# Cross attention over eight cores: the last key's share added after the gather, norms ahead of the K split, and a key maximum found by TensorE and VectorE

### What is the reference?

```python
# cross attention, 16 heads of 16; context (64, 257, 256)
q = heads(layernorm(x) @ Wq.T + bq) / sqrt(16)
k, v = heads(ctx @ Wk.T + bk), heads(ctx @ Wv.T + bv)
x = x + merge(softmax(q @ k.T) @ v) @ Wo.T + bo
# linear attention: 64 features a head; stab of the keys is one maximum over all tokens and heads
dd = data_n @ proj.T
stab = max(dd, axis=-1) if is_query else max(dd)
feature = ratio * (exp(dd - diag - stab) + 1e-4)
```

### What was edited?

Each partition keeps, multiplies and gathers the last key's V row of its own head alone: the loaded row has 68 columns instead of 272, GpSimd writes its product into an extra slot of `o_sum`, VectorE copies the product with V out of PSUM instead of adding to it, the gather DMAs bring both parts (each twice the bytes, in two pieces), and `divide` adds them once a tile. The two normalisations stand in front of the K split, and so before the division. The key maximum over the partitions is found by a transpose on TensorE, a reduction on VectorE, a product with a row of ones on TensorE and a copy on VectorE, ahead of the last query logs; of the 45 dummy transposes that keep TensorE active, 6 stand before it and 24 behind it.

```diff
-WARM_TURNS_DRAIN = (8, 12, 6, 45)
+WARM_TURNS_DRAIN = (8, 12, 6, 6, 24)
...
-        v_last_rows = sb("xa_v_last_rows", [P, BPT, HEADS, VALUE_COLS])
-        last_part = sb("xa_last_part", [P, 2, GROUPS, GROUP_HEADS, VALUE_COLS])
-        o_sum = sb("xa_o_sum", [P, SUM_SLOTS, GROUP_HEADS, GROUPS, VALUE_COLS])
-        o_raw = sb("xa_o_raw", [P, 2, GROUP_HEADS, GROUPS, VALUE_COLS])
+        v_last_rows = sb("xa_v_last_rows", [P, BPT, GROUPS, VALUE_COLS])
+        LAST_PART = GROUP_HEADS
+        o_sum = sb("xa_o_sum", [P, SUM_SLOTS, GROUP_HEADS + 1, GROUPS, VALUE_COLS])
+        o_raw = sb("xa_o_raw", [P, 2, 2, GROUP_HEADS, GROUPS, VALUE_COLS])
...
+        turned_max, spread_max = kbank[0][:, 0:P], kbank[0][:, P:P + 1]
...
+        def wait_gathered(engine, n):
+            if n >= SUM_SLOTS:
+                engine.wait_ge(o_gathered[(n - SUM_SLOTS) % BPT], 16 * GROUP_HEADS * ((n - SUM_SLOTS) // BPT + 1))
...
             def load_row(n):
                 if n >= BPT:
                     sp.wait_ge(last_weighed, n - BPT + 1)
-                sp.dma_start(v_last_rows[:, n % BPT].rearrange("p h d -> p (h d)"), g.v_last_dram[n:n + 1, :].partition_broadcast(P)).then_inc(row_loaded[n % BPT], 16)
+                sp.dma_start(v_last_rows[:, n % BPT].rearrange("p g d -> p (g d)"),
+                             g.v_last_dram[n].unsqueeze(1).to_broadcast([GROUP_HEADS, SEQ, GROUPS * VALUE_COLS])).then_inc(row_loaded[n % BPT], 16)
...
                 sp.wait_ge(o_summed, n + 1)
+                sp.wait_ge(last_weighed, n + 1)
                 for j in range(GROUP_HEADS):
-                    sp.dma_start(o_raw[SEQ * b:SEQ * (b + 1), t % 2, j], o_sum[SEQ * j:SEQ * (j + 1), n % SUM_SLOTS, j]).then_inc(o_gathered[b], 16)
+                    both = slice(j, LAST_PART + 1, LAST_PART - j)
+                    sp.dma_start(o_raw[SEQ * b:SEQ * (b + 1), t % 2, :, j], o_sum[SEQ * j:SEQ * (j + 1), n % SUM_SLOTS, both]).then_inc(o_gathered[b], 16)
...
             def weigh_last(n):
                 pool.wait_ge(row_loaded[n % BPT], 16 * (n // BPT + 1))
                 pool.wait_ge(probs_ready, GROUPS * (n + 1))
-                if n >= 2:
-                    pool.wait_ge(o_summed, n - 1)
-                wide = [P, GROUPS, GROUP_HEADS * VALUE_COLS]
-                nc.gpsimd.tensor_tensor(last_part[:, n % 2].rearrange("p g j d -> p g (j d)"), v_last_rows[:, n % BPT].rearrange("p (g j) d -> p g (j d)", g=GROUPS),
-                                        probs[:, n % 2, :, KEYS - 1:KEYS].to_broadcast(wide), ALU.mult).then_inc(last_weighed, 1)
+                wait_gathered(pool, n)
+                nc.gpsimd.tensor_tensor(o_sum[:, n % SUM_SLOTS, LAST_PART], v_last_rows[:, n % BPT],
+                                        probs[:, n % 2, :, KEYS - 1:KEYS].to_broadcast([P, GROUPS, VALUE_COLS]), ALU.mult).then_inc(last_weighed, 1)
...
-            pool.wait_ge(k_max_ready, 1)
-            nc.gpsimd.partition_all_reduce(g.k_max_every[:, :], g.k_max[:, :], P, bass.bass_isa.ReduceOp.max).then_inc(k_max_reduced, 1)
-            pool.wait_ge(k_max_reduced, 1)
-            nc.gpsimd.tensor_scalar(g.neg_k_max[:, :], g.k_max_every[:, :], -1.0, None, ALU.mult).then_inc(k_max_negated, 1)
...
-            def sum_heads(n):
+            def copy_heads(n):
                 dve.wait_ge(o_ready, n + 1)
-                dve.wait_ge(last_weighed, n + 1)
-                if n >= SUM_SLOTS:
-                    dve.wait_ge(o_gathered[(n - SUM_SLOTS) % BPT], 16 * GROUP_HEADS * ((n - SUM_SLOTS) // BPT + 1))
-                nc.vector.tensor_tensor(o_sum[:, n % SUM_SLOTS].rearrange("p j g d -> p g j d"), heads_out, last_part[:, n % 2], ALU.add).then_inc(o_summed, 1)
+                wait_gathered(dve, n)
+                nc.vector.tensor_copy(o_sum[:, n % SUM_SLOTS, 0:LAST_PART].rearrange("p j g d -> p g j d"), heads_out).then_inc(o_summed, 1)
...
-                nc.vector.reciprocal(inv_sum[:, :, :], o_raw[:, t % 2, :, :, HEAD_DIM]).then_inc(inv_ready, 1)
+                both = o_raw[:, t % 2].rearrange("p a j g d -> p a (j g d)")
+                nc.vector.tensor_tensor(both[:, 0], both[:, 0], both[:, 1], ALU.add).then_inc(parts_added, 1)
+                dve.wait_ge(parts_added, t + 1)
+                nc.vector.reciprocal(inv_sum[:, :, :], o_raw[:, t % 2, 0, :, :, HEAD_DIM]).then_inc(inv_ready, 1)
...
+            def reduce_key_max():
+                dve.wait_ge(k_max_turned, 1)
+                nc.vector.tensor_reduce(g.neg_k_max[0:1, :], turned_max[0:1, :], AX_X, ALU.max, negate=True).then_inc(k_max_reduced, 1)
+                dve.wait_ge(k_max_spread, 1)
+                nc.vector.tensor_copy(g.neg_k_max[:, :], spread_max).then_inc(k_max_negated, 1)
...
-                if n + 2 < BATCHES:
-                    split_k(n + 2, 0)
-                    split_k(n + 2, 1)
-                if b == 0 and is_tile(t - 1):
-                    divide(t - 1)
                 if b == 3 and is_tile(t + 2):
                     normalize_x(t + 2)
...
                     normalize(t - 1, t - 1 + Y_SLOT, 1, yn, yn_ready)
+                if n + 2 < BATCHES:
+                    split_k(n + 2, 0)
+                    split_k(n + 2, 1)
+                if b == 0 and is_tile(t - 1):
+                    divide(t - 1)
...
             find_key_max()
+            reduce_key_max()
             own_query_logs(1)
...
             keep_warm(nc, g, vbank, WARM_TURNS_DRAIN[3])
+            pe.wait_ge(k_max_ready, 1)
+            nc.tensor.transpose(turned_max[0:1, :], g.k_max[:, :], g.ident[:, :]).then_inc(k_max_turned, 1)
+            pe.wait_ge(k_max_reduced, 1)
+            nc.tensor.matmul(spread_max, g.ones[0:1, :], g.neg_k_max[0:1, :], start=True, stop=True).then_inc(k_max_spread, 1)
+            keep_warm(nc, g, vbank, WARM_TURNS_DRAIN[4])
```

More of the change, by code:

```diff
@@ L122, in cross_attention @@
         ctx_last = sb("xa_ctx_last", [P, CH, BATCH])
-        v_last = sb("xa_v_last", [BATCH, HEADS, VALUE_COLS])
-        v_last_rows = sb("xa_v_last_rows", [P, BPT, HEADS, VALUE_COLS])
-        last_part = sb("xa_last_part", [P, 2, GROUPS, GROUP_HEADS, VALUE_COLS])
-        o_sum = sb("xa_o_sum", [P, SUM_SLOTS, GROUP_HEADS, GROUPS, VALUE_COLS])
-        o_raw = sb("xa_o_raw", [P, 2, GROUP_HEADS, GROUPS, VALUE_COLS])
+        v_last = sb("xa_v_last", [BATCH, GROUP_HEADS, GROUPS, VALUE_COLS])
+        v_last_rows = sb("xa_v_last_rows", [P, BPT, GROUPS, VALUE_COLS])
+        LAST_PART = GROUP_HEADS
+        o_sum = sb("xa_o_sum", [P, SUM_SLOTS, GROUP_HEADS + 1, GROUPS, VALUE_COLS])
+        o_raw = sb("xa_o_raw", [P, 2, 2, GROUP_HEADS, GROUPS, VALUE_COLS])
         inv_sum = sb("xa_inv_sum", [P, GROUP_HEADS, GROUPS])
@@ L194, in cross_attention @@
             sem("xa_" + n) for n in ("last_weighed", "o_summed", "inv_ready", "o_ready", "o_divided", "values_set"))
+        parts_added = sem("xa_parts_added")
         o_gathered = [sem(f"xa_o_gathered{b}") for b in range(BPT)]
@@ L209, in cross_attention @@
         k_max_ready, k_max_reduced, k_max_negated, other_reduced = (sem("la_" + n) for n in ("k_max_ready", "k_max_reduced", "k_max_negated", "other_reduced"))
+        k_max_turned, k_max_spread = sem("la_k_max_turned"), sem("la_k_max_spread")
         FIRST_OTHER = OWN
@@ L303, in _ @@
             sp.wait_ge(last_copied, 1)
-            sp.dma_start(g.v_last_dram, v_last[:, :, :].rearrange("p h d -> p (h d)")).then_inc(last_stored, 16)
+            sp.dma_start(g.v_last_dram, v_last[:, :, :, :].rearrange("p j g d -> p j (g d)")).then_inc(last_stored, 16)
             load_batch(BPT + 1)
@@ L411, in _ @@
             ins.then_inc(values_set, 1)
-            nc.gpsimd.memset(v_last[:, :, :], 1.0).then_inc(values_set, 1)
+            nc.gpsimd.memset(v_last[:, :, :, :], 1.0).then_inc(values_set, 1)
             refine_rstd(0, slice(0, EARLY), slice(0, 1))
@@ L671, in divide @@
                     dve.wait_ge(o_turned, t)
-                nc.vector.reciprocal(inv_sum[:, :, :], o_raw[:, t % 2, :, :, HEAD_DIM]).then_inc(inv_ready, 1)
+                both = o_raw[:, t % 2].rearrange("p a j g d -> p a (j g d)")
+                nc.vector.tensor_tensor(both[:, 0], both[:, 0], both[:, 1], ALU.add).then_inc(parts_added, 1)
+                dve.wait_ge(parts_added, t + 1)
+                nc.vector.reciprocal(inv_sum[:, :, :], o_raw[:, t % 2, 0, :, :, HEAD_DIM]).then_inc(inv_ready, 1)
                 dve.wait_ge(inv_ready, t + 1)
-                nc.vector.tensor_tensor(o_rows[:, :].rearrange("p (g j d) -> p j g d", g=GROUPS, j=GROUP_HEADS), o_raw[:, t % 2, :, :, 0:HEAD_DIM],
+                nc.vector.tensor_tensor(o_rows[:, :].rearrange("p (g j d) -> p j g d", g=GROUPS, j=GROUP_HEADS), o_raw[:, t % 2, 0, :, :, 0:HEAD_DIM],
                                         inv_sum[:, :, :].unsqueeze(3).to_broadcast([P, GROUP_HEADS, GROUPS, HEAD_DIM]), ALU.mult).then_inc(o_divided, 1)
@@ L761, in _ @@
             dve.wait_ge(values_set, 2)
```

(16 more changed lines are left out.)

### What did one profiled run look like?

How to read it: one execution, slowest core, us unless ns; L and a number is a source line. 1 busy time by engine, 2 the same in 40 slices (tenths; PEclk the granted TensorE clock), 3 DMA queues, 4 the chain that set the end, 5 groups by cost and what they waited for, 6 DMA issues and landing times. The chain is left out here.

```text
span 820.2 us, 15693 instructions; the slowest of 8 cores (813.6 to 820.2 us)
## 1 busy us (share of the span) xinstructions
PE 739.7 (90%) x5635; PEld 697.7 (85%) x5635; DVE 566.3 (69%) x1045; ACT 469.5 (57%) x1008; POOL 448.2 (55%) x642
## 2 busy tenths in 40 slices
PE   3989999999999999999999999977678989999876
PEld 2889899899999999998999999975667878988865
DVE  2666676777677776767676766635466999889773
ACT  3666667676677667676686776422233445647330
POOL 4684675674674755865757748222114547676330
PEclk9899999999999999999999999999797999999999
DMA  5342231232342233323242422100325315332000
GB/s 148 83 106 51 71 91 53 70 89 53 73 94 73 71 67 55 64 53 70 44 71 46 64 46 39 19 5 1 71 90 159 96 50 181 100 132 78 1 1 13
DMA packets 43944, 56.22 MB, mean 69 GB/s; under 512 B 17430, under 2 KB 29402, under 8 KB 43868
## 3 DMA queue, kind: packets, MB, share of 16 engines
q1 hardware_dynamic: 43868, 55.22, 27.5%
HBM read 52.63 MB, written 0.33 MB: 65 GB/s over the span
## 5 line engine op out<-in xcount | busy, mean ns | idle before, releaser
L648 DVE SCALAR_TENSOR_TENSOR xa_kT<-xa_kbank,xa_bk,xa_kT 64x258 fp32r<-64x258 f32 x256 | 124.5, 486 | 71.2 <-ACT xa_kT L511 67.3
L903 PE MATMUL xa_vbank<-xa_v,xa_probsT 128*128 128x68 f32 x1024 | 125.7, 277 | 7.7 <-DVE xa_probsT L658 6.3
L903 PEld LDWEIGHTS xa_vbank<-xa_v,xa_probsT 128*128 128x128 f32 x1024 | 121.1, 194 | 13.4 <-issue 13.0
L511 ACT ACTIVATE xa_kT<-xa_kbank,xa_bk 128x516 fp32r<-128x516 f32 x128 | 88.3, 692 | 57.2 <-PE xa_kbank L858 55.2
L366 POOL TENSOR_TENSOR xa_ctx_lo<-xa_ctx_ring,xa_ctx_hi 128x516 fp32r<-128x516 f32 x64 | 84.4, 1319 | 55.5 <-ACT xa_ctx_hi L495 55.4
L524 ACT ACTIVATE xa_probs<-xa_score,xa_neg_max 128x257 f32<-128x257 f32 x256 | 100.5, 484 | 9.7 <-DVE xa_neg_max L654 9.6
L376 POOL TENSOR_TENSOR xa_q_heads_twice<-xa_wk,xa_head_masks 128x512 fp32r<-128x512 f32 x64 | 68.7, 1093 | 51.1 <-ACT xa_q_hi L506 51.1
L654 DVE TENSOR_REDUCE xa_neg_max<-xa_score 128x2 f32<-128x514 f32 x128 | 82.4, 683 | 2.7 <-PE xa_score L885 2.7
L858 PE MATMUL xa_kbank<-xa_ctx_hi,xa_wk_hi 128*128 128x258 f32 x256 | 80.4, 314 | 4.0 <-DVE xa_kT L648 3.3
L394 POOL TENSOR_TENSOR xa_last_part<-xa_v_last_rows,xa_probs 128x272 f32<-128x272 f32 x64 | 42.1, 658 | 70.8 <-issue 52.6
L871 PE MATMUL xa_vbank<-xa_wv_hi,xa_ctx_hi 128*128 128x256 f32 x256 | 77.9, 304 | 0.1
(11 more groups left out here) (308 smaller groups left out, 2028.3 us busy)
## 6 DMA issues: line engine op xcount, KB each, us to landing
xa_ctx_ring<-in_ctxT SPq DMA_DIRECT2D x64, 258.0 KB, 3.1
xa_v_last_rows<-v_last_dram SPq DMA_DIRECT2D x64, 136.0 KB, 4.2
mo_wv_raw<-in_mo_wv SPq DMA_DIRECT2D x16, 512.0 KB, 4.1
mo_wo_raw<-in_mo_wo SPq DMA_DIRECT2D x16, 512.0 KB, 4.6
xa_o_raw<-xa_o_sum SPq DMA_DIRECT2D x256, 8.5 KB, 1.8
mo_wqk_raw<-in_mo_wqk SPq DMA_DIRECT2D x4, 512.0 KB, 3.9
mo_wv_raw<-in_ff_w SPq DMA_DIRECT2D x4, 512.0 KB, 3.8
x<-in_x SPq DMA_DIRECT2D x14, 128.0 KB, 2.9
```

Of the source, the lines that this page charges most:

```text
L511: nc.scalar.activation(kT[:, n % 2, c], kbank[c][:, 0:KEY_COLS].unsqueeze(1).to_broadcast([P, 2, KEY_COLS]), ACT.Identity, bias=bk[:, c:c ...
L648: ins = nc.vector.scalar_tensor_tensor(kT[group_rows[1 - half], n % 2, c, half], kbank[c][rows, 0:KEY_COLS], bk[rows, c:c + 1], kT[rows, n ...
L903: ins = nc.tensor.matmul(heads_out[:, gr].rearrange("p j d -> p (j d)"), probsT[:, gr // 2, 2 * kc + gr % 2], v[:, n % 2, kc, heads].rearr ...
```

### How long did it take before?

| | |
|---|---|
| median of 3 timed runs | 829.11 us (829.11 to 831.47) |
| the profiled execution's own time | 822.03 us |
| its span, slowest core | 820.2 us |
| spans of all cores | 813.6 to 820.2 us |
| TensorE busy | 739.7 us, 90% of the span |
| VectorE, ScalarE, GpSimd busy | 566.3, 469.5, 448.2 us |

### What was expected?

TensorE was taken to bound the kernel through the 64 batches of cross attention. From 829.1 us, -5.5 us in the drain and +2 us in the loop (+4 addition, -2 norms) gave 825.6, predicted as 825.5 us, range 821.5 to 829.0.

### Did it help?

New time over old: 1.0258, so slower.

The changed kernel takes 848.69 us (848.09 to 850.70, four runs) where the kernel before takes 829.11 us (821.17 to 831.47): the ratio is 1.0258, with a 95% interval of 1.0187 to 1.0328. The forecast was 825.5 us. In some executions, of any kernel here, one die ran at a lower clock and the time was longer; the times and ratios of the experiments leave these out. A ratio is estimated from all the other runs and can differ by up to 0.3% from that of the two medians.

The account below looks back on a forecast made before the run.

Parts of the forecast that it names:

- What bounds the loop: Cross attention's 64 batches: TensorE bounds them, so work taken from GpSimd and the DMA queues is worth almost nothing.
- The price of the addition: Division, once a tile: one more addition ahead of the reciprocal costs 0.3 us for each of 15 tiles, about +4 us.
- case for the other side: Division: addition and doubled gather pieces push it 0.6 us or more every tile, about 10 us, 833 us; chance slower 0.11.
- The norms ahead of the K split: Fourth step of every tile: norms fill VectorE's idle time, the copy of probabilities comes 0.6 us sooner, -2 us.
- The key maximum: Drain: maximum found by turn, reduction, product and copy in about 2 us; last exponential ends sooner, -5.5 us, all on the path.

### Why was the prediction wrong?

**The main cause.** The changed kernel is 2.58% slower mainly because its longer and later division on VectorE (once a tile the new addition, a reciprocal and a multiply) runs under GpSimd's split of the next context (a subtraction over 516 columns). That the collision is the cause is shown from both sides: with GpSimd's split merely held until the division is done, the changed kernel goes from 1.0258 to 1.0038 of the time before; and an operation of 0.44 us without effect, put ahead of the reciprocal in the otherwise unchanged kernel, makes that one 1.0233 of its time. In the profile, in 11 to 13 of 16 tiles of a core where it was 3 to 7, the multiply of 0.42 us takes mostly 1.09 to 1.10 us, or the added addition up to 1.56 us instead of 0.44; TensorE's waits for the divided heads from 30 to 540 us grow from 3.4 to 11.0 us; and its granted clock over that stretch falls from 0.99 to 0.96 on the slowest cores, about 15 us of full speed. With the split held those waits are 3.2 us and the clock is 0.98 to 0.99; the rest of the fall goes with the place of the norms, below.

The Trainium skill, page "SBUF — State Buffer", section "Who interferes with whom", says that a VectorE instruction with two inputs in SBUF contends with a GpSimd instruction that reads SBUF, and that "Issue order, not op shape, decides who blocks." The traces agree: in the kernel before, with the multiply 0.02 us ahead of the split, the multiply takes 0.42 us and the split 1.55 us; with the multiply 0.01 us behind it, they take 1.55 and 1.28 us.

**What bounds the loop: right.** TensorE was said to bound it, GpSimd's work and the DMA queues to be worth nothing by themselves. GpSimd's busy time fell by 23 us over the whole kernel and the DMA engines' share in the loop from 0.30 to 0.22, and no time came of it that the runs could tell: with the two losses taken out the kernel takes 0.9894 of the time before, with the new key maximum alone 0.9944, and the intervals meet.

**The price of the addition: the step that failed.** The extra addition in each tile's division was priced by its length alone: 0.3 of its 0.44 us passed on per tile, about 4 us in all. Its length was as expected (0.44 us). But the end of the division moved by 1.3 us in the common tile (0.44 of addition, 0.67 of a longer multiply, 0.15 of later landing of the heads and 0.04 between instructions), and by about 2 us where the addition itself was caught; all of this together cost about 18 us, by the time that holding GpSimd's split gives back. With the split held and the addition still in place, TensorE waits no longer for the divided heads than before (3.2 and 3.4 us), so it is the collision that costs and not the length. It didn't need the addition either: with the addition left out the multiply was still caught in 9 to 12 of 16 tiles, and the kernel took 838.2 us. The forecast's case for the other side named 0.6 us or more a tile and 833 us; neither the collision nor the clock was in it. The start times on both engines stood in the trace before the change, often with a margin of 0.02 us, and four tiles of its slowest core already showed the multiply at 1.37 to 1.55 us.

**The clock: left out.** The forecast counted waits as waits alone. In one tile in which TensorE idled for 1.47 us before the transpose, the next 7 us were granted 0.56, mostly at 1.2 GHz; after most idle times of about 0.7 us the clock stayed full. By an estimate from the fall of 0.03 over 510 us, 15 us, about three fifths of the 25 us lost in the loop are of this kind.

**The norms ahead of the K split: wrong sign.** They were to fill idle time of VectorE and bring 2 us. That idle time ends with ScalarE's rounded K, and the roots that the norms need come from GpSimd later than that in many tiles (in one tile of the kernel before, 1.6 us later): VectorE now waits 12.6 us for them from 30 to 540 us, with the K split stuck behind, and TensorE 5.5 us, up to 1.5 us at a time. With the norms alone put back the changed kernel takes 840.4 us instead of 848.7, a ratio of 1.0147 instead of 1.0258; with GpSimd's split held, putting them back takes it from 1.0038 to 0.9894. So they cost 1.1 to 1.4%, where a gain of 2 us was forecast.

**The key maximum: right.** A gain of 5.5 us was forecast, all on the path. In the profiles the time from the known maximum to the last exponential fell from about 11 us to between 5.2 and 6.2, and the kernel before with this part alone takes 822.4 us where the kernel before takes 826.2 (ratio 0.9944, 0.9908 to 0.9981). That is a little less than the 5.5 us, though its interval holds them; the later stages took 2.3 us longer, and why stays open. The whole exchange took 2.4 us instead of 8.2 on the slowest core. The Trainium skill, page "GPSIMD Engine Reference", section "4.1 Engine selection", names GpSimd as the engine for reductions along the partitions; here, for one value a partition, TensorE and VectorE together were the faster way, and the measurement decides.

**The account closes.** From the changed kernel's 1.0258, holding the split alone gives 2.2%, putting the norms back alone 1.1%, and both together 3.6%: the kernel then takes 822.0 us beside 830.4 (ratio 0.9894). The 0.3% between the sum and the pair is within the intervals. That this is a larger gain than the forecast 3.5 us doesn't bear the forecast out, as it is another kernel than the one that was priced.

### What carries over to other kernels?

Before adding even a short VectorE operation that reads two tensors in SBUF, look in the trace at what GpSimd starts in the next microsecond: in this kernel the margin between the two was some hundredths of a microsecond, and a landing of the gathered data 0.15 us later was enough to spend it. If they meet and GpSimd has time to spare, make it wait for the critical operation; here that was one semaphore wait and 2.2%. And an operation moved into idle time on an in-order engine pays only if its inputs are there by then, as everything behind it waits too. Both could be read from the start times of the kernel before.

### What did the runs show of the hardware?

- The blocking went either way by hundredths of a microsecond: the multiply of 128x256 took 0.42 us when it started 0.02 us ahead of GpSimd's 128x516 subtraction and 1.55 us when it started 0.01 us behind it. The one that came second ended later than it would have alone by the rest of the first, less about 0.14 us. The reciprocal, with one tensor input, kept its 0.25 us in the middle of the same subtraction in the changed kernel.
- Short idle times of TensorE can cost more in clock than in waiting: 1.47 us of waiting was followed by 7 us at a granted clock of 0.56, which is 3 us. The length of one idle time doesn't settle it: of ten between 0.55 and 0.73 us before the same transpose on that core, three were followed by 0.76 over the next 7 us and seven by 1.00.
- GpSimd's reduction over the partitions has a span of 0.38 us in the profile, but GpSimd's next instruction, which waits for it, starts 7.42 us after that span's end. Its span is no measure of its cost.
- The two losses were nearly additive: 2.2% and 1.1% when each was taken out alone, 3.6% together (1.0258 to 0.9894).
